# Feed-forward start: other order of row loads, splits and first additions, and eight biases added later

**Profile.** One profiled execution on the slowest core, in us unless ns is written; L12 is line 12 of the kernel. 1 busy time (PEld: TensorE's weight loads), 2 busy tenths in 40 slices (PEclk: granted clock), 3 DMA queues, 4 the chain that ended last, 5 costly groups with the idle time before them and its releaser, 6 DMA issues.

```text
span 2252.3 us, 34615 instructions
## 1 busy us (share of the span) xinstructions
PE 2123.3 (94%) x11176; PEld 1724.2 (77%) x11176; DVE 1452.6 (64%) x1950; ACT 1087.4 (48%) x1700; POOL 1180.6 (52%) x717
## 2 busy tenths in 40 slices
PE   6898989999997999799999999999889999999999
PEld 4777766666666888688888899999667877877877
DVE  6787766777765888445655537776856565756563
ACT  3444447888884877622222336666523232223231
POOL 0111137999997887400000068777667376665463
PEclk8999988999998999899999999999999999999999
DMA  5678763333324765377898657878988699797795
GB/s 187 206 237 259 249 184 86 96 105 98 99 68 135 274 228 215 131 237 260 302 324 272 217 195 281 303 299 303 323 292 279 219 321 327 252 298 253 253 320 194
DMA packets 259627, 516.92 MB, mean 230 GB/s; under 512 B 20978, under 2 KB 136690, under 8 KB 240964
## 3 DMA queue, kind: packets, MB, share of 16 engines
q1 hardware_dynamic: 259524, 515.60, 69.0%
HBM read 359.81 MB, written 155.45 MB: 229 GB/s over the span
## 4 chain that ended last, share of the span: by engine, by line
PE 69%; DVE 10%; DMA 8%; issue 5%; ACT 5%; POOL 2%; SPq 1%; DVEq 0%; ACTq 0%; POOLq 0%
PE s_m_psG L2341 8%; PE s_m_psU L2341 8%; PE s_psF L2925 7%; PE s_psF L2926 7%; PE s_psF L2927 7%; PE s_w_psA L1907 5%; PE s_w_psB L1907 5%; PE s_psO L922 4%; DMA s_q_xc<-xP 4%; PE s_psS L868 4%; PE s_psX L899 3%; DVE s_a_mx L948 1%; DMA s_f_xs<-xnT 1%; PE s_w_psT L1939 1%; PE s_w_psR L1406 1%
## 5 line engine op out<-in xcount | busy, mean ns | idle before, releaser
L1053 POOL TENSOR_TENSOR s_a_pl<-s_a_pf,s_a_ph 128x1024 fp32r<-128x1024 f32 x128 | 302.0, 2394 | 22.2 <-ACT s_a_pf L1010 22.0
L2880 POOL TENSOR_TENSOR s_f_xs<-s_f_xl,s_f_xs 128x1024 f32<-128x1024 f32 x80 | 203.7, 2546 | 165.4 <-DMA s_f_xs<-xnT 165.4
L2077 POOL TENSOR_TENSOR s_w_yl<-s_w_y,s_w_yh 128x1024 fp32r<-128x1024 f32 x32 | 76.1, 2404 | 365.9 <-ACT s_w_yh L1987 365.9
L948 DVE TENSOR_REDUCE s_a_mx<-s_psS 128x1 f32<-128x512 f32 (+2 forms) x248 | 179.2, 754 | 98.8 <-PE s_psS L876 98.4
L2759 ACT ACTIVATE s_f_xh<-s_f_xs 128x1024 fp32r<-128x1024 f32 x80 | 84.8, 1060 | 309.9 <-POOL s_f_xs L2880 309.9
L2808 DVE TENSOR_TENSOR s_f_xl<-s_f_xs,s_f_xh 128x1024 fp32r<-128x1024 f32 x80 | 102.1, 1277 | 188.9 <-ACT s_f_xh L2759 188.9
L2925 PE MATMUL s_psF<-s_f_wh,s_f_xh 128*128 128x512 f32 x448 | 178.7, 399 | 9.7 <-DVE s_f_acc L2823 8.6
L449 POOL TENSOR_TENSOR s_q_qk<-s_q_ra,s_q_rb 128x1024 f32<-128x1024 f32 x16 | 37.7, 2359 | 276.6 <-DVE s_q_rb L692 276.6
L2926 PE MATMUL s_psF<-s_f_wl,s_f_xh 128*128 128x512 f32 x448 | 177.8, 397 | 0.0
L2927 PE MATMUL s_psF<-s_f_wh,s_f_xl 128*128 128x512 f32 x448 | 177.6, 396 | 0.0
L1007 ACT ACTIVATE s_a_ph<-s_psX 128x1024 fp32r<-128x1024 f32 (+1 forms) x160 | 150.6, 941 | 53.7 <-PE s_psX L904 50.0
(11 more groups left out here) (335 smaller groups left out, 6351.3 us busy)
## 6 DMA issues: line engine op xcount, KB each, us to landing
s_f_xl<-xnT SPq DMA_DIRECT2D x112, 512.0 KB, 5.3
s_f_xs<-xnT SPq DMA_DIRECT2D x80, 512.0 KB, 6.8
s_q_xt<-xT SPq DMA_DIRECT2D x16, 1024.0 KB, 7.7
s_q_xc<-xP SPq DMA_DIRECT2D x16, 1024.0 KB, 9.7
hsD<-s_q_hs SPq DMA_DIRECT2D x16, 1024.0 KB, 4.9
s_w_hin<-hsD SPq DMA_DIRECT2D x16, 1024.0 KB, 4.9
hs<-s_w_res SPq DMA_DIRECT2D x16, 1024.0 KB, 3.9
s_m_raw<-giT SPq DMA_DIRECT2D x32, 512.0 KB, 5.8
```

Of the source, the lines that this page charges most:

```text
L948: dve.tensor_reduce(mx[:, slot % 2, qi:qi + 1], psS[:, off:off + (qi + 1) * P], AX, ALU.max).then_inc(mx_ok, 1)
L1053: pool.tensor_tensor(pl[:, r, cols], pf[:, j - 1], ph[:, r, cols], ALU.subtract).then_inc(pl_ok, 1)
L2880: pool.tensor_tensor(xs[i % 3][:], xl[u % 4][:].bitcast(F32), xs[i % 3][:], ALU.add if product(u)[1][1][2] > 0 else ALU.subtract).then_inc ...
```

**Timings so far.**

| | us |
|---|---|
| median of 3 runs | 2253.05 |
| lowest, highest | 2245.42, 2260.81 |
| profiled execution, its own time | 2254.39 |
| its span | 2252.3 |
| TensorE busy | 2123.3 (94%) |
| VectorE busy | 1452.6 (64%) |
| GpSimd busy | 1180.6 (52%) |
| ScalarE busy | 1087.4 (48%) |
| granted clock of TensorE, mean | 0.972 |

**Task.**

```python
    def _dequant(weight_q, scale, zp):
        ...
        w = (q - zp[:, :, None]) * scale[:, :, None]
        return w.reshape(N, K)
    w = _dequant(weight_q, scale, zp)
    out = jnp.einsum('bsk,nk->bsn', x, w)
    return out + bias
...
x = x + _L0_xattn_ref(_layernorm(x, axis=-1), ...)
x = x + _L0_ffn_ref(_layernorm(x, axis=-1), L0_ffn_weight_q, L0_ffn_scale, L0_ffn_zp, L0_ffn_bias)
```

**Change tried.** On the one queue: rows of unit 2 are loaded between weight pieces 4 and 5 instead of behind two accumulators; the loads of unit 7 move behind the hook's next step; the loads of units 10 and 11 are issued before the last transposed tile is stored. On ScalarE: the high parts of units 0 and 1 are made one step of the write earlier, by a new hook (`early`). On VectorE: the low part of unit 3 and the addition of unit 1 come before the update of the last tile but one, those after them move up in the same way. Eight accumulators, (0, 0, 0, j), get their bias two units after the addition of unit 24 + j (in GpSimd's loop) instead of before their first addition at unit 8 + j; VectorE then waits for the load of the accumulator alone. The adding of biases is in GpSimd's loop ordered by a new list, `biased`. The amount of arithmetic and of bytes is the same.

```diff
--- before.py
+++ after.py
@@ -1986,7 +1986,7 @@
                 act.wait_ge(ab_mm, count(s - 2, 2, 2))
             act.activation(yh[:, p, part], yraw[:, part], ACT.Copy).then_inc(y_hi, 1)
 
-        def scalar(act, after, amid, between):
+        def scalar(act, after, amid, between, early):
 
             act.add_instruction(mybir.InstLoadActFuncSet(
                 name=nc.get_next_instruction_name(), engine=mybir.EngineType.Activation, act_func_set_id=EXP_LN_SET))
@@ -2049,6 +2049,8 @@
                     act.activation(dlT[:], psT[0][0:S0, 0:P], ACT.Copy).then_inc(dl_ok, 1)
                     if not live(1):
                         amid()
+                    elif not live(0):
+                        early()
                 if live(0):
                     hi_y(act, s, p, 1)
                 if live(2):
@@ -2543,6 +2545,10 @@
         base_at[1, 1, 0, j] = (STEPS + 3) * PAIRS + j - 3
     bases = sorted(base_at, key=lambda cell: (base_at[cell], cell[1]))
     base_of = {cell: b for b, cell in enumerate(bases)}
+    late = {(0, 0, 0, j): 3 * PAIRS + j for j in range(PAIRS)}
+    bias_at = {cell: late[cell] + 2 if cell in late else base_at[cell] + 3 for cell in bases}
+    biased = sorted(bias_at, key=lambda cell: (bias_at[cell], cell[1]))
+    bias_of = {cell: b for b, cell in enumerate(biased)}
     RB, RY, RW = 6, 3, 5
 
     with ExitStack() as ctx:
@@ -2674,12 +2680,14 @@
                 load_piece(sp, 1)
             if i == 1:
                 sp.wait_ge(w2["ab_mm"], 2 * TILES)
-                for n in range(2, HK):
+                for n in range(2, 5):
+                    load_piece(sp, n)
+                load_x(sp, 2)
+                for n in range(5, HK):
                     load_piece(sp, n)
                 sp.dma_start(fb[0][:].rearrange("p c n -> p (c n)"), io["fbias"][:, 0:2 * H]).then_inc(fb_in, 16)
                 load_base(sp, bases[0])
                 load_base(sp, bases[1])
-                load_x(sp, 2)
                 load_base(sp, bases[2])
                 load_base(sp, bases[3])
                 load_x(sp, 3)
@@ -2694,8 +2702,8 @@
                 for kt in range(4, HK):
                     load_piece(sp, HK + kt)
                 load_x(sp, 6)
+            if i == 2:
                 load_x(sp, 7)
-            if i == 2:
                 load_base(sp, bases[12])
                 load_base(sp, bases[13])
                 load_base(sp, bases[14])
@@ -2708,18 +2716,18 @@
                 load_second(sp, 9)
                 for b in range(16, 20):
                     load_base(sp, bases[b])
+                load_x(sp, 10)
+                load_second(sp, 10)
+                load_x(sp, 11)
+                load_second(sp, 11)
             if i == 4:
                 sp.wait_ge(w2["t_ev"], 4 * TILES)
-                load_x(sp, 10)
-                load_second(sp, 10)
                 for b in range(20, 24):
                     load_base(sp, bases[b])
                 sp.dma_start(fb[1][:].rearrange("p c n -> p (c n)"), io["fbias"][:, 2 * H:]).then_inc(fb_in, 16)
 
         def sync(sp):
             w2["drained"](sp)
-            load_x(sp, 11)
-            load_second(sp, 11)
             for n in pieces(SEAM - 1):
                 load_piece(sp, n)
             for u in range(SEAM, UNITS + 1):
@@ -2770,8 +2778,6 @@
 
         def scalar_ahead(act, i):
             if i == 0:
-                hi_x(act, 0)
-                hi_x(act, 1)
                 hi_piece(act, 0)
                 hi_piece(act, 1)
 
@@ -2781,6 +2787,10 @@
                 hi_piece(act, n)
             for u in range(2, 5):
                 hi_x(act, u)
+
+        def scalar_early(act):
+            hi_x(act, 0)
+            hi_x(act, 1)
 
         def scalar_between(act, i):
             if i == 1:
@@ -2815,10 +2825,12 @@
         def finish(dve, u):
             dve.wait_ge(mm_ok, u + 1)
             for (half, n, sign), cell in zip(product(u)[3], touched(u)):
-                if cell not in last_add:
-                    dve.wait_ge(b_ok, base_of[cell] + 1)
-                else:
+                if cell in last_add:
                     dve.wait_ge(y_ok, adds[last_add[cell] + 1])
+                if cell in late and cell not in last_add:
+                    dve.wait_ge(base_in[base_of[cell] % RB], 16 * (base_of[cell] // RB + 1))
+                elif cell not in late or u > late[cell]:
+                    dve.wait_ge(b_ok, bias_of[cell] + 1)
                 last_add[cell] = u
                 dve.tensor_tensor(acc(cell)[:], acc(cell)[:], psF[u % 2][:], ALU.add if sign > 0 else ALU.subtract).then_inc(y_ok, 1)
 
@@ -2830,9 +2842,9 @@
                     lo_piece(dve, n)
                 lo_x(dve, 2)
                 finish(dve, 0)
+                lo_x(dve, 3)
+                finish(dve, 1)
             if i == 1:
-                finish(dve, 3)
-                lo_x(dve, 5)
                 lo_x(dve, 6)
             if i == 2:
                 finish(dve, 5)
@@ -2843,11 +2855,11 @@
 
         def vector_amid(dve, i):
             if i == 0:
-                lo_x(dve, 3)
-                finish(dve, 1)
-            if i == 1:
                 finish(dve, 2)
                 lo_x(dve, 4)
+            if i == 1:
+                finish(dve, 3)
+                lo_x(dve, 5)
             if i == 2:
                 finish(dve, 4)
                 for n in range(HK, HK + 4):
@@ -2869,6 +2881,8 @@
         def with_bias(pool, cell):
             b = base_of[cell]
             pool.wait_ge(base_in[b % RB], 16 * (b // RB + 1))
+            if cell in late:
+                pool.wait_ge(y_ok, adds[late[cell] + 1])
             pool.wait_ge(fb_in, 16 * (cell[0] + 1))
             pool.tensor_tensor(acc(cell)[:], acc(cell)[:], fb[cell[0]][:, cell[2]], ALU.add).then_inc(b_ok, 1)
 
@@ -2901,14 +2915,13 @@
             add_second(pool, 8)
             with_bias(pool, bases[15])
             add_second(pool, 9)
-            with_bias(pool, bases[16])
             for u in range(SEAM, UNITS):
                 if u + 2 < UNITS:
                     add_second(pool, u + 2)
                 for n in pieces(u - 2):
                     add_piece(pool, n)
-                for cell in bases[17:]:
-                    if base_at[cell] == u - 3:
+                for cell in biased[16:]:
+                    if bias_at[cell] == u:
                         with_bias(pool, cell)
 
         def unit(pe, u):
@@ -2942,7 +2955,7 @@
 
         return dict(sync=sync, tensor=tensor, scalar=scalar, gpsimd=gpsimd, vector=vector, sync_ahead=sync_ahead,
                     tensor_ahead=tensor_ahead, scalar_ahead=scalar_ahead, vector_ahead=vector_ahead, gpsimd_ahead=gpsimd_ahead,
-                    tensor_amid=tensor_amid, scalar_amid=scalar_amid, scalar_between=scalar_between, vector_amid=vector_amid)
+                    tensor_amid=tensor_amid, scalar_amid=scalar_amid, scalar_between=scalar_between, scalar_early=scalar_early, vector_amid=vector_amid)
 
 
 def build_rest(nc, io, k, zone):
@@ -2995,7 +3008,7 @@
             w1["scalar"](act, lambda i: mlp["scalar_ahead"](act, i))
             mlp["scalar"](act, w2["scalar_ahead"], w2["hi_y"])
             w2["scalar"](act, lambda i: ffn["scalar_ahead"](act, i), lambda: ffn["scalar_amid"](act),
-                         lambda i: ffn["scalar_between"](act, i))
+                         lambda i: ffn["scalar_between"](act, i), lambda: ffn["scalar_early"](act))
             ffn["scalar"](act)
 
         @block.gpsimd
```

**Predicted.** The prediction took no single engine as the limit where the change acts, with TensorE waiting in turn for VectorE, loads and GpSimd, and TensorE as the bound afterwards. Savings of 3 + 4 + 4 = 11 us gave 2242 us, range 2231 to 2252.

**Outcome.** About level: a run takes 0.45% less time than it did.

| | before | changed |
|---|---|---|
| median, 20 runs each | 2254.73 us | 2244.07 us |
| lowest, highest | 2245.35, 2269.23 | 2232.66, 2255.55 |
| profiled execution, its own time | 2254.39 | 2255.55 |
| its span | 2252.3 | 2253.5 |

Ratio 0.9955, 95% interval 0.994 to 0.997: 10 us faster, between 7 and 14 us (10.7 us between the medians).

What follows compares the result with a forecast made beforehand.

Steps and rivals of the forecast that it cites:

- 3 us at the seam: Between second write and products: VectorE's splits and bank releases go ahead of the write's updates; 3 us less.
- 4 us from the loads: At 1650 to 1672 us: row loads of units 10 and 11 issued earlier; 4 of TensorE's 6.9 idle us saved.
- 4 us from the biases: At 1672 to 1700 us: GpSimd without the 2.28 us bias lets TensorE set the pace; six units times 0.7 us.
- The forecast's step: Rows of units 10 and 11 no longer stand ahead of the weight pieces; 4 of 6.9 idle us counted.
- most of what unit 3 gained was lost at the transposes: At the seam: ScalarE still holds the transposes until unit 4's rows land, so much of unit 3's gain is lost.
- the wait ahead of unit 7 fell: At the seam: an earlier last update removes most of the 3.8 us wait before unit 7.
- The step that missed here: Splitting the first two row blocks earlier frees ScalarE about 2 us; weight pieces land no earlier, so it counts nothing.
- The change of pace: GpSimd's unit falls from 6.3 to 4.1 us without the bias; TensorE then sets some 5.6 us a unit.
- nothing forecast but the shift: After the changed stretch: the 11 us saved reach the end, with no further gain counted.
- the stage is bound by TensorE: What comes after the change is TensorE-bound, busy 542.1 of 552 us, so the saving reaches the end.
- The strongest way to a slower kernel: Transfers truly limit the seam, earlier additions delay the write's updates, last tile stored 8 us later: 2261 us; no separate chance.

**Why the prediction was nearly right in sum, and where its terms were off.**

The forecast was 11 us less, 2242 us, made of 3 us at the seam between the write and the products, 4 us from the loads, 4 us from the biases, and nothing else. Measured were 2254.73 and 2244.07 us, 10 us less with an interval of 7 to 14. A unit is 24 matmuls, 112 in all; the seam is the stretch in which units 0 to 7 run between the last steps of the second write. From the write's first matmul to unit 17 (the second unit of the third product) the traces show 8.4 us less, and behind unit 17 another 3.

**The main cause: the row loads of units 10 and 11 leave ahead of the last transposed tile.** With them moved alone the time was 2246.24 us against 2250.48 of the kernel before in the same series (ratio 0.9963), and unit 17 came 4.0 us sooner; moved on top of the new order of the seam they gave 4.1 us. Before, these 2 MB stood behind the tile and ahead of the weight pieces of the third product, in a stretch where the transfers ran at 381 GB/s and a share of 1.02. The forecast's step was that the rows no longer stand ahead of the pieces, which takes 4 of the 6.9 us that TensorE waited there; it held, and so did its size. What it did not name is that the larger part came at unit 10, and by the rows themselves: its wait of 3.8 us for an addition that stood behind the split of its own late rows went away, while the wait ahead of unit 11, where the pieces are split, fell from 3.1 to 2.3 us. That the sum at unit 17 is 4.0 us is in part luck: with the loads alone unit 8 came 2.5 us later than before, over more matmuls at half clock ahead of the moved loads, and from unit 8 to unit 17 it took 58.2 us instead of 64.6.

**The seam: 3 us forecast, 2.9 measured** (3.0 on top of the moved loads). With only the new order of splits and additions, its early hook and the loads of units 2 and 7, unit 3 started 3.9 us sooner behind the write's last matmul, unit 8 4.2 us sooner. As forecast, most of what unit 3 gained was lost at the transposes (in the changed kernel a wait of 3.4 us for ScalarE is new), and the wait ahead of unit 7 fell, from 3.8 to 1.0 us (1.6 with the new order alone). **The step that missed here is the early hook, the high parts of units 0 and 1 made one step earlier, which was counted as nothing.** ScalarE waited 5.0 us for rows that had not landed, with the write's softplus and normalisation behind, and TensorE waited 1.95 us for the normalised tile. With the hook taken out of the changed kernel the write's last matmul came 2.1 us sooner. What that costs in the end is open: without the hook unit 8 came 1.2 us later in all and unit 17 1.0 us sooner, and the ratio to before was 0.9956, against 0.9955 with it.

**The biases: 4 us forecast, 1.3 measured; this is the term that was mis-sized.** The change of pace came as forecast. GpSimd was busy 28.0 of 28 us at 6.3 us a unit; without the bias units 12 to 17 took 28.0 us, both on the kernel before and in the changed one, where they took 31.7 and 31.8 with it, 3.8 us less, and TensorE set the pace. But between units 8 and 12, which the forecast left out, 2.1 and 2.4 us were lost: with the late biases alone unit 12 started 2.9 us later than before (0.8 of it later at unit 8 already), and with the biases put back into the changed kernel it started 2.3 us sooner. So 1.3 us are left in one direction and 1.4 in the other. About half of the loss can be read in the timelines. GpSimd, relieved of the bias, starts its next 128x1024 addition sooner, ahead of a split of VectorE instead of behind it, and the split is held: ahead of unit 10 in the changed kernel it took 2.44 us, with the biases put back 1.23; ahead of unit 11 with the late biases alone 2.60 us, in the kernel before 1.52. TensorE waits for the addition behind that split. Another part is the clock: at unit 11, behind a wait, TensorE ran 11 to 14 matmuls at 0.43 us instead of 0.23 (granted clock 0.50 and 0.51, its 1.2 GHz level) in the three traces with late biases, and 0 to 8 in the five without. With the late biases against without them that is four more, on the kernel before (11 and 7) as in the changed one (12 and 8), an estimated 4 x 0.2 = 0.8 us. Why the clock stayed down longer there was not settled, and no run takes the two parts singly.

**Behind unit 17: nothing forecast but the shift, 3 us measured.** The kernel before took 542.4 and 543.4 us from unit 17 to the end in two traces, the changed one 539.4, and the five variants, each with part of the change, 538.3 to 540.2. The two traces of before share a wait of 2.2 us about 199 us behind unit 17 and eight matmuls at half clock after it, some 3.8 us together; the others have at most 1.4 us of wait there and no such run of slow matmuls. That the stage is bound by TensorE, as the forecast said, hid this: it was busy 542.1 of 552 us, and part of the 10 us between was free to go. It was gone with every part of the change, so it seems to hang on the phase in which loads and products meet, but that is argued, not shown.

The parts add up: 1.3 + 4.0 + 2.9 = 8.2 us against 8.4 for the whole up to unit 17. The overshoot in the biases (2.7 us) and the missing gain behind unit 17 (3 us) cancelled. That the sum came out close is luck to that extent.

The strongest way to a slower kernel, that the saturated transfers are the true limit and the last tile is stored 8 us later, did not come: units 12 to 17 of the changed kernel ran every 5.6 us with the transfers at 297 GB/s and a share of 0.92, and GpSimd's waits for rows, up to 2.9 us, did not reach TensorE.

**What to carry to other kernels.**

When an engine that is busy all the time is relieved, the gain is the change of pace times the units in that stage, less what its start loses; compare the start of the first and of the last unit, not only the pace. Ask also what the relieved engine starts sooner, and whose instruction that holds up: here it was a split that TensorE waited for. Where one queue issues everything, look at what stands ahead of the transfer that ends the wait, and move what can go earlier ahead of the blocking wait. Work given to an engine earlier than its operand lands makes what stands behind it late, here the write's last matmul by 2.1 us: a hook is free only if the load has landed by then.

**What the runs showed that was not expected.**

Where executions scatter by 1%, a landmark inside the trace resolves what totals cannot: from the write's first matmul to unit 17 the kernel before took 411.5 and 411.7 us in its two traces, and three parts summed to the whole within 0.2 us, while two of the three had intervals across 1 in their totals. The landmark matters: the same two traces are 2.0 us apart at unit 4 and 1.8 at unit 7, and 0.2 at unit 8.

VectorE's splits of a 128x512 weight piece took from 0.69 to 2.9 us in one stretch. In the changed kernel one that met a GpSimd addition:

```profile
1680.26 3.23 POOL L2894 TENSOR_TENSOR s_f_xs<-s_f_xl,s_f_xs 128x1024 f32<-128x1024 f32 x1
```

```profile
1681.19 2.86 DVE L2823 TENSOR_TENSOR s_f_wlB<-s_f_ws,s_f_whB 128x512 fp32r<-128x512 f32 x1
```

VectorE's 128x512 subtraction ended 0.6 us after GpSimd's addition, about its bare duration of 0.69 us, and so was held until that addition ended. VectorE's additions of a PSUM bank, which read one operand from SBUF and the other from PSUM, took 0.67 to 0.69 us in all 192 cases of this trace. The Trainium skill, page "SBUF — State Buffer", section "SBUF: two separate sides", says that the pair of ports which the two engines share is taken by one instruction until its end, and that the other blocks fully, where the VectorE instruction has two inputs in SBUF and the GpSimd one reads SBUF. This trace agrees with it, by the 2.86 us of the subtraction and by the additions from PSUM that never grew.
